# Pairing small matmuls on TensorE: two quads' first filter products side by side, and two bias rows side by side

## The chip, the cores and the metric

The kernel runs on one core of one Trainium2 chip. The metric is the device time of one launch in microseconds (us). Before the change three runs took 1849.31, 1851.30 and 1852.76 us, median 1851.3.

## The reference, cut to what matters

A graph network of two layers on 50,000 nodes and 50,000 edges, 128 channels, all float32.

```python
h = jnp.maximum(_layernorm(x), 0.0)                            # all nodes
# layer 0, on h: edge filter, message, sum per target, MLP
ef = shifted_softplus(basis @ Wf1 + bf1) @ Wf2 + bf2           # per edge
messages = (h @ W_lin.T)[senders] * ef
agg = segment_sum(messages, receivers)
x = x + shifted_softplus(agg @ Wm1 + bm1) @ Wm2 + bm2
# layer 1, on the normed new x
h = jnp.maximum(_layernorm(x), 0.0)
x = x + (h @ W_self.T + b_self) + segment_mean(h[dst] @ W_neigh.T + b_neigh, src)
```

The basis has 50 functions per edge, so `basis @ Wf1` contracts over 50 rows. In layer 0 the node features are fetched by `src` and the messages are summed per `dst`; `dst` is sorted.

## The kernel before, in words

The rows are cut into 98 quads of 512 (four tiles of 128). After a preparation of about 0.22 ms (positions of the edges in bins) comes the main stage, which the change touches: a software pipeline written out by hand. Step s works on quad s-1, s-2, ... s-18 in different phases, and every engine (and the queues of SP and POOL) walks through its own `step` function in program order; semaphores tie them together. `over_steps` runs 116 steps, in loops of four. `even` and `odd` are the parity of s and its opposite, used to pick one of two buffers. A last stage sums rows per source and writes the output; it isn't touched.

The edge side, in step s on TensorE (PE): `filter_up` (`basis @ Wf1` of quad s, 50 rows, 512 columns, into bank `u_ps`), `product(... proj ...)` (`h @ W_lin.T` of quad s-2 into `proj_ps`), `product(... filt ...)` (filter 2 of quad s-1 into `filt_ps`, with a bias row), `turn(xn ...)` (a transpose of four tiles). The node side: `block_sums` (messages summed with one-hot matrices, 64 rows each, the two halves of the array alternating), `mlp` (with a bias row), `edge_rows` (also 64 rows each), `nu` (L1151), `neigh`, `turn(nxn ...)`, and `self` (with a bias row). `self`, `mlp` and `neigh` share bank `node_ps`, so each of them waits until VectorE (DVE) has read the one before: `ys` (L904) reads self, `x` (L897) reads mlp, `h1s` (L910) reads neigh.

A bias row is a matmul of 3 rows by 512 columns in bf16 (three bf16 parts that add up to the float32 bias), which opens the accumulation of a bank; the four float32 matmuls of `product` then add to it. A float32 matmul call shows as two records in the trace.

The bases lie at partitions 0 to 49 for even quads and 64 to 113 for odd quads (`BASIS_AT`), and ScalarE (ACT) makes them for two quads at once, in even steps only (`make_basis`, L998 and L1002).

Names in the rows: `hT` and `nhT` are transposed features copied out of PSUM by ACT (L1036), `efb` is filter 2 copied by ACT, `msgw` the message (DVE, L870), `aggs` the block sums copied by ACT (L1036), `hot` and `hotT` one-hot matrices (DVE, L882 and L917), `comb` the normed nodes. `wf` stands for wf1 (L1105) and wf2 (L1092), `wm` for wm1 and wm2.

SP's queue issues in each step: four `win` loads, two `dst_keys` loads (they wait until DVE has written `hotT`), four `hwin` loads, the stores of messages, of `h1s`, of `ys`, the load of `nx`, and in even steps two `ew` loads. The store of `h1s` of quad s-13 is waited for by the DVE write of `h1s` two quads on, since `h1s` has two buffers. The store of `ys` ends at quad 60; later ones are kept in SBUF.

Of the kernel before, what the change touches and what calls it, by code (L numbers as in the profile page):

```python
# [9 lines left out]
P = 128  # L10
# [7 lines left out]
BASIS = 50  # L18
BASIS_AT = (0, 64)
TILES = QUADS * QT  # L20
HALF = P // 2
# [130 lines left out]
def gnn_kernel(nc, ins, out_dram):  # L152
# [5 lines left out]
    with ExitStack() as ctx:  # L158
# [456 lines left out]
        with nc.If(unfit == 0), ExitStack() as fast:  # L615
# [9 lines left out]
            with ExitStack() as sems:  # L625
# [40 lines left out]
                u_ps, turn_ps, proj_ps, filt_ps, _, _, nu_ps, node_ps = bank  # L666
# [146 lines left out]
                def _(dve):  # L813
# [113 lines left out]
                    def step(s, even, odd, pair, slot, late):  # L927
                        if there(s - 8):
                            one_hots(s - 8, even)
                        if there(s - 17):  # L930
                            edge_hots(s - 17, odd)
                        if there(s - 12):
                            hidden_out(s - 12, even)
                        if there(s - 3):
                            message(s - 3, odd)
# [28 lines left out]
                        if there(s - 1):  # L964
                            mean_shift(s - 1, emv[:, odd, :, :], rstd[:], shift[:], e_rstd, e_shift)
                            soften(s - 1, u_ps[:], bf1_low, ln_out[:], su[:], e_softln, e_filter, e_soft)
# [24 lines left out]
                def _(act):  # L991
# [54 lines left out]
                    def step(s, even, odd, pair, slot, late):  # L1046
# [27 lines left out]
                        if there(s - 1):  # L1074
                            clamp(s - 1, u_ps[:], bf1_top, clampu[:], e_u, e_clamp)
                            exponential(s - 1, clampu[:], eu[:], e_clamp, e_exp)
# [7 lines left out]
                def _(pe):  # L1084
                    def product(q, ps, left, weights_, b, has_left, used, done):

                        pe.wait_ge(has_left, q + 1)
                        wait_used(pe, used, q, 1)
                        if b is not None:
                            nc.tensor.matmul(ps[:], ones3[0:3, :], bias3[0:3, b, :], start=True, stop=False)  # L1090
# [10 lines left out]
                    def filter_up(q, par, pair, slot):  # L1101
                        pe.wait_ge(basis_ready, pair + 1)
                        wait_used(pe, e_soft, q, 1)
                        at = BASIS_AT[par]
                        nc.tensor.matmul(u_ps[:], wf1[at:at + BASIS, :], basis[at:at + BASIS, slot, :], start=True, stop=True).then_inc(e_u, 1)  # L1105
# [24 lines left out]
                    def step(s, even, odd, pair, slot, late):  # L1130
                        if there(s - 11):
                            wait_used(pe, n_hn, s - 11, 1)
                            if at_first(s - 11, 1):
                                pe.wait_ge(n_x1, s - 10 + 1)
                            product(s - 11, self_ps, nhT, wself, 2, n_hT, n_y, n_self)
# [16 lines left out]
                        if there(s):  # L1152
                            filter_up(s, even, pair, slot)
# [1008 lines left out]
```

## Time and profile before

| | us |
|---|---|
| median of three runs | 1851.3 |
| the profiled execution, its own time | 1849.3 |
| its span | 1847.0 |
| PE busy | 1657.1 (90%) |
| DVE busy | 1480.1 (80%) |
| POOL busy | 1125.1 (61%) |
| ACT busy | 1087.4 (59%) |

The span is what lies between the first and the last instruction; 2.3 us of the execution's own time lie around it. Busy shares are averages over stages with different limits. The page's row of 40 slices shows PE at 9 of 10 or more from the eighth slice to the thirtieth, with a granted clock of 9 (full) there; that is the main stage. A busy PE is modelled from starts and is not PE at its peak, so the pace of its groups has to be read from the timeline. The timeline prints, for each group, its start, how long it was busy, the engine, the line, what it writes and reads, and in brackets the engine's idle time before it with what ended it.

### The profile page before, as it was taken

The page shows a single profiled execution, that of the slowest core. Times are in us where ns is not written, and L with a number is a line of the kernel's source. Part 1 is how long each engine was busy: PE and PEld are TensorE (multiplying, and loading weights), DVE is VectorE, ACT ScalarE, POOL GpSimd, SP SyncE. Part 2 cuts the span into 40 slices and gives each one's busy share as a digit, 9 for nine tenths or more (in the row PEclk, how much of TensorE's full clock was granted, in tenths as well). Part 3 has the DMA queues.
Part 4 walks back from the last instruction along what each step waited for, and adds up shares of the span by engine and source line. Part 5 has one row for each costly group of instructions (what it writes and reads, how often), then busy time and mean ns, then how long its engine had stood idle before and what let it go on. Part 6 is the DMA issues. An engine that isn't in the chain of part 4 may idle for free. (4 is left out here: it accounts for less than half of the span.)

```text
span 1847.0 us, 49790 instructions
## 1 busy us (share of the span) xinstructions
PE 1657.1 (90%) x13156; PEld 1264.9 (68%) x13156; DVE 1480.1 (80%) x4720; ACT 1087.4 (59%) x2615; POOL 1125.1 (61%) x938
## 2 busy tenths in 40 slices
PE   2649678999999999999999999999999738988997
PEld 1223246777777777777777777777777528888997
DVE  8998646888888888888888888888888517777886
ACT  1007577877777777777777777777764203333333
POOL 5980144366666666666666666667654545665776
PEclk9769869999999999999999999999999859999999
DMA  2000025677777777777777776667666538999886
GB/s 82 0 0 1 22 77 146 181 207 211 224 212 218 212 220 220 211 210 218 218 209 211 213 202 191 189 194 199 196 178 181 152 109 258 271 273 269 249 224 173
DMA packets 293579, 333.96 MB, mean 181 GB/s; under 512 B 42220, under 2 KB 233710, under 8 KB 293486
## 3 DMA queue, kind: packets, MB, share of 16 engines
q1 hardware_dynamic: 216654, 255.35, 48.0%
q0 software_dynamic: 25088, 51.83, 10.0%
q10 hardware_dynamic: 51744, 25.70, 4.7%
q8 instruction: 39, 0.64, 0.1%
q14 instruction: 54, 0.44, 0.1%
HBM read 212.96 MB, written 119.75 MB: 180 GB/s over the span
## 5 line engine op out<-in xcount | busy, mean ns | idle before, releaser
L787 POOL DMA_INDIRECT xg<-in_x,srcs x392 | 416.5, 1063 | 396.7 <-issue 332.5
L798 POOL DMA_INDIRECT row_table<-row_out,posq x392 | 387.8, 989 | 168.7 <-issue 115.3
L1263 PE MATMUL psum<-bin_rows,bin_hot 128*128 128x129 f32 x2352 | 293.6, 283 | 46.7 <-DVE bin_hot L1236 46.4
L1263 PEld LDWEIGHTS psum<-bin_rows,bin_hot 128*128 128x128 f32 x2352 | 277.8, 196 | 62.6 <-DVE bin_hot L1236 31.7
L1236 DVE TENSOR_TENSOR bin_hot<-iota,bin_rel 128x1536 f32<-128x1536 f32 x98 | 175.5, 1791 | 5.3
L1126 PE MATMUL psum<-hwin,hotT 64*128 64x128 f32 x2352 | 165.6, 290 | 15.6 <-DMA hwin<-h_table 14.5
L1126 PEld LDWEIGHTS psum<-hwin,hotT 64*128 64x128 f32 x2352 | 146.4, 196 | 28.1 <-issue 13.3
L1030 ACT ACTIVATE xn<-xg,shift,rstd 128x128 f32<-128x128 f32 x392 | 161.0, 495 | 0.0
L1114 PE MATMUL psum<-hot,win 64*128 64x128 f32 x2352 | 158.4, 281 | 2.6 <-DVE hot L882 2.6
L1114 PEld LDWEIGHTS psum<-hot,win 64*128 64x128 f32 x2352 | 139.5, 188 | 14.7 <-DVE hot L882 3.2
L1092 PEld LDWEIGHTS psum<-wneigh,nhT 128*128 128x128 f32 x784 | 95.9, 192 | 70.3 <-issue 70.0
L1105 PE MATMUL psum<-basis,wf 50*128 50x512 f32 x196 | 114.9, 667 | 26.5 <-DVE su L859 20.4
L1278 ACT ACTIVATE x<-psum,inverse 128x128 f32<-128x128 f32 x200 | 57.0, 368 | 133.6 <-DVE inverse L1246 133.6
L1036 ACT ACTIVATE nhT<-psum 128x512 f32<-128x512 f32 x98 | 58.5, 597 | 125.3 <-PE psum L1098 119.2
L569 ACT ACTIVATE psum<-psum,cols 128x196 f32<-128x196 f32 x130 | 51.1, 393 | 128.0 <-PE psum L544 128.0
L1007 ACT ACTIVATE nclamp<-psum,cols 128x512 f32<-128x512 f32 x98 | 67.3, 687 | 94.9 <-PE psum L1151 94.9
L1090 PE MATMUL psum<-bias,ones 3*128 3x512 bf16 x294 | 114.3, 389 | 9.3 <-DVE h1s L910 7.8
L1092 PE MATMUL psum<-wf,su 128*128 128x128 f32 x784 | 117.2, 294 | 0.0
L1092 PE MATMUL psum<-wm,nsu 128*128 128x128 f32 x784 | 115.0, 290 | 0.0
L1092 PEld LDWEIGHTS psum<-wf,su 128*128 128x128 f32 x784 | 98.1, 196 | 23.1 <-issue 23.1
L1092 PE MATMUL psum<-wself,nhT 128*128 128x128 f32 x784 | 113.5, 288 | 0.0
L1092 PE MATMUL psum<-wneigh,nhT 128*128 128x128 f32 x784 | 113.0, 287 | 0.0
(174 smaller groups left out, 3707.1 us busy)
## 6 DMA issues: line engine op xcount, KB each, us to landing
bin_rows<-row_table SPq DMA_DIRECT2D x196, 195.0 KB, 3.2
win<-msg_table SPq DMA_DIRECT2D x392, 96.8 KB
hwin<-h_table SPq DMA_DIRECT2D x392, 96.0 KB
msg_table<-msgw SPq DMA_DIRECT2D x98, 258.0 KB
nx<-in_x_nodes SPq DMA_DIRECT2D x98, 256.0 KB
h_table<-h1s SPq DMA_DIRECT2D x98, 256.0 KB
y_table<-ys SPq DMA_DIRECT2D x61, 256.0 KB
out<-xg ACTq DMA_DIRECT2D x50, 256.0 KB, 3.8
```

The costliest lines, as they stand in the source:

```text
L787: nc.gpsimd.indirect_dma_start(out=xg[:, par, t, :], out_offset=None, in_=ins["x"], in_offset=bass.IndirectOffsetOnAxis(ap=srcs[:, par, t: ...
L798: nc.gpsimd.indirect_dma_start(out=row_dram, out_offset=bass.IndirectOffsetOnAxis(ap=posq[:, par, t:t + 1], axis=0), in_=row_out[:, par, t ...
L1007: nc.scalar.activation(c, ups, ACT.Relu, bias=high, scale=-1.0).then_inc(done, 1)
L1030: last = nc.scalar.activation(out[:, t, :], source[:, t, :], ACT.Relu, bias=shift_[:, t:t + 1], scale=rstd_[:, t:t + 1])
L1036: nc.scalar.activation(out, ps, func).then_inc(done, 1)
L1090: nc.tensor.matmul(ps[:], ones3[0:3, :], bias3[0:3, b, :], start=True, stop=False)
L1092: last = nc.tensor.matmul(ps[:, t * P:(t + 1) * P], left[:, t * P:(t + 1) * P], weights_[:], start=(b is None), stop=(b is None or t == QT ...
L1105: nc.tensor.matmul(u_ps[:], wf1[at:at + BASIS, :], basis[at:at + BASIS, slot, :], start=True, stop=True).then_inc(e_u, 1)
L1114: last = nc.tensor.matmul(tile_ps(agg_at, 2 * g + h), win[half_of(h), par, g, w, 0:C], hot[half_of(h), par, g, w, :], start=(w == 0), stop ...
L1126: last = nc.tensor.matmul(tile_ps(rows_at, 2 * g + h), hotT[half_of(h), par, g, w, :], hwin[half_of(h), par, g, w, :], start=(w == 0), sto ...
L1236: nc.vector.tensor_tensor(bin_hot[:, par, :, :, :], iota4[:].rearrange("p (b n) -> p b n", b=2).unsqueeze(2).broadcast_to([P, 2, BTILES, B ...
L1263: last = nc.tensor.matmul(bank[2 * slot + b][:, h * MW:(h + 1) * MW], bin_hot[:, slot % 2, b, w, h * P:(h + 1) * P], bin_rows[:, slot, b, ...
```

## The change: what it does

1. `filter_up` runs in even steps only and issues both quads' first filter products behind each other: partitions 0 to 49 into bank `u_even`, 64 to 113 into bank `u_odd`. Before, each step issued one, into the one bank `u_ps`. To free a bank, `proj_ps` and `filt_ps` become one bank (`edge_ps`).
2. The bias row of `self` moves from the start of the next step to a place beside the bias row of filter 2. It reads partitions 64 to 66 of the same constants (`third` is 1 there too now), the other one partitions 0 to 2. Its wait for `h1s` (`n_hn`) moves along.
3. Since filter 2 now shares its bank with the projection, the projection is issued earlier (behind `edge_rows`), and its reader, the message, goes ahead of `h1s` and `hotT` on DVE. The bias row of filter 2 gets a wait for the message.

```diff
-                u_ps, turn_ps, proj_ps, filt_ps, _, _, nu_ps, node_ps = bank
+                u_even, turn_ps, edge_ps, u_odd, _, _, nu_ps, node_ps = bank
+                u_of = (u_even, u_odd)
+                proj_ps = filt_ps = edge_ps
...
+                        if there(s - 3):
+                            message(s - 3, odd)
+                        if there(s - 12):
+                            hidden_out(s - 12, even)
                         if there(s - 17):
                             edge_hots(s - 17, odd)
-                        if there(s - 12):
-                            hidden_out(s - 12, even)
-                        if there(s - 3):
-                            message(s - 3, odd)
...
                         wait_used(pe, e_soft, q, 1)
-                        at = BASIS_AT[par]
-                        nc.tensor.matmul(u_ps[:], wf1[at:at + BASIS, :], basis[at:at + BASIS, slot, :], start=True, stop=True).then_inc(e_u, 1)
+                        for par, at in enumerate(BASIS_AT):
+                            nc.tensor.matmul(u_of[par][:], wf1[at:at + BASIS, :], basis[at:at + BASIS, slot, :], start=True, stop=True).then_inc(e_u, 1)
...
                         if there(s - 11):
-                            wait_used(pe, n_hn, s - 11, 1)
...
-                            product(s - 11, self_ps, nhT, wself, 2, n_hT, n_y, n_self)
+                            product(s - 11, self_ps, nhT, wself, 2, n_hT, n_y, n_self, biased=True)
...
+                        if there(s - 2):
+                            pe.wait_ge(e_filter_sb, s - 2 + 1)
+                            product(s - 2, proj_ps, hT, wlin, None, e_hT, e_msg, e_proj)
...
-                        if there(s):
-                            filter_up(s, even, pair, slot)
+                        if even == 0 and there(s):
+                            filter_up(s, pair, slot)
...
-                        if there(s - 2):
-                            product(s - 2, proj_ps, hT, wlin, None, e_hT, e_msg, e_proj)
+                        if there(s - 10):
+                            wait_used(pe, n_hn, s - 10, 1)
...
                         if there(s - 1):
-                            product(s - 1, filt_ps, su, wf2, 0, e_soft, e_filter_sb, e_filter)
+                            wait_used(pe, e_filter_sb, s - 1, 1)
+                            wait_used(pe, e_msg, s - 1, 1)
+                            bias_row(filt_ps, 0, 0)
+                        if there(s - 10):
+                            bias_row(self_ps, 2, HALF)
+                        if there(s - 1):
+                            product(s - 1, filt_ps, su, wf2, 0, e_soft, e_filter_sb, e_filter, biased=True)
...
-    consts[:, 3 * P:3 * P + 3] = np.arange(P)[:, None] == np.arange(3)
+    consts[:, 3 * P:3 * P + 3] = np.arange(P)[:, None] % HALF == np.arange(3)
```

What stands on TensorE between the self bias row of one step and the next filter product, in the steady loop before (one step, from the block sums on; the bias row of self is the one ahead of `wself`):

```order
L1114 MATMUL psum<-hot,win 128x128 x12
L1090 MATMUL psum<-bias,ones 128x512
L1092 MATMUL psum<-wm,nsu 128x128 x4
L1126 MATMUL psum<-hwin,hotT 128x128 x12
L1151 MATMUL psum<-aggs,wm 128x512
L1105 MATMUL psum<-basis,wf 128x512
L1092 MATMUL psum<-wneigh,nhT 128x128 x4
L1098 MATMUL psum<-ident,comb 128x128 x4
L1092 MATMUL psum<-wlin,hT 128x128 x4
L1090 MATMUL psum<-bias,ones 128x512
L1092 MATMUL psum<-wf,su 128x128 x4
L1098 MATMUL psum<-ident,xn 128x128 x4
```

And on TensorE now, an even step (line numbers of the changed kernel; L1088 is the bias row, L1112 the pair):

```order
L1121 MATMUL psum<-hot,win 128x128 x12
L1088 MATMUL psum<-bias,ones 128x512
L1098 MATMUL psum<-wm,nsu 128x128 x4
L1133 MATMUL psum<-hwin,hotT 128x128 x12
L1098 MATMUL psum<-wlin,hT 128x128 x4
L1158 MATMUL psum<-aggs,wm 128x512
L1112 MATMUL psum<-basis,wf 128x512 x2
L1098 MATMUL psum<-wneigh,nhT 128x128 x4
L1104 MATMUL psum<-ident,comb 128x128 x4
L1088 MATMUL psum<-bias,ones 128x512 x2
L1098 MATMUL psum<-wf,su 128x128 x4
L1104 MATMUL psum<-ident,xn 128x128 x4
```

An odd step has the same rows without L1112. The two bias rows stand together behind the transpose of `comb`, and `wself` of the next step follows the transpose of `xn` with nothing between them.

On VectorE, the piece behind the nodes' statistics, before:

```order
L826 BN_AGGR nmv<-nstats 128x2 x4
L882 TENSOR_TENSOR hot<-iota,rel 128x768
L917 TENSOR_TENSOR hotT<-dst_keys,reach 128x768
L910 TENSOR_TENSOR h1s<-psum,bneigh 128x512
L870 TENSOR_TENSOR msgw<-psum,efb 128x4x128
```

And now:

```order
L828 BN_AGGR nmv<-nstats 128x2 x4
L884 TENSOR_TENSOR hot<-iota,rel 128x768
L872 TENSOR_TENSOR msgw<-psum,efb 128x4x128
L912 TENSOR_TENSOR h1s<-psum,bneigh 128x512
L919 TENSOR_TENSOR hotT<-dst_keys,reach 128x768
```

The message moved from the end of the four to the second place, and `hotT` went last. ACT, POOL and SP issue the same instructions in the same order as before.

## Rows read from the trace of the kernel before

**Rows 1.** Stretch: us, busy PE, PEld, DVE, ACT, POOL (xcount), PEclk, DMA share, GB/s.
```profile
370.70:1363.40 992.70, 992.70 (x8344) 752.38 (x8343) 854.63 (x3413) 746.20 (x1621) 665.51 (x644) 1.00 0.72 209
```
**Rows 2.** Timeline of PE: start, busy us, engine, line, operation; one early step.
```profile
382.92 1.12 PE L1105 MATMUL psum<-basis,wf 50*128 50x512 f32 x2
```
**Rows 3.** Timeline of PE, one whole step in the middle.
```profile
811.90 1.12 PE L1105 MATMUL psum<-basis,wf 50*128 50x512 f32 x2
812.95 1.16 PE L1092 MATMUL psum<-wneigh,nhT 128*128 128x128 f32 x8
813.95 0.60 PE L1098 MATMUL psum<-ident,comb 128*128 128x128 f32 x4
814.38 1.06 PE L1092 MATMUL psum<-wlin,hT 128*128 128x128 f32 x8
815.37 0.38 PE L1090 MATMUL psum<-bias,ones 3*128 3x512 bf16 x1
815.69 1.16 PE L1092 MATMUL psum<-wf,su 128*128 128x128 f32 x8
816.68 0.60 PE L1098 MATMUL psum<-ident,xn 128*128 128x128 f32 x4
817.21 0.39 PE L1090 MATMUL psum<-bias,ones 3*128 3x512 bf16 x1
817.53 1.16 PE L1092 MATMUL psum<-wself,nhT 128*128 128x128 f32 x8
818.62 1.61 PE L1114 MATMUL psum<-hot,win 64*128 64x128 f32 x24
820.16 0.39 PE L1090 MATMUL psum<-bias,ones 3*128 3x512 bf16 x1
820.47 1.16 PE L1092 MATMUL psum<-wm,nsu 128*128 128x128 f32 x8
821.56 1.61 PE L1126 MATMUL psum<-hwin,hotT 64*128 64x128 f32 x24
823.10 1.12 PE L1151 MATMUL psum<-aggs,wm 128*128 128x512 f32 x2
```
**Rows 4.** Timeline of DVE: a self read, and what follows at the next neigh read.
```profile
806.47 0.69 DVE L904 TENSOR_TENSOR ys<-psum,x 128x512 f32<-128x512 f32 x1 [0.59 <-PE psum L1092]
813.08 0.96 DVE L917 TENSOR_TENSOR hotT<-dst_keys,reach 128x768 f32<-128x768 int32 x1
814.15 0.69 DVE L910 TENSOR_TENSOR h1s<-psum,bneigh 128x512 f32<-128x512 f32 x1
```
**Rows 5.** Timeline behind the full stage: a bias row that waits for h1s.
```profile
1397.96 0.69 DVE L910 TENSOR_TENSOR h1s<-psum,bneigh 128x512 f32<-128x512 f32 x1 [0.68 <-DMA h_table<-h1s]
1398.70 0.38 PE L1090 MATMUL psum<-bias,ones 3*128 3x512 bf16 x1 [1.43 <-DVE h1s L910]
```
**Rows 6.** Timeline of ACT: from the nodes' transpose to the block sums.
```profile
802.41 0.60 ACT L1036 ACTIVATE nhT<-psum 128x512 f32<-128x512 f32 x1 [1.48 <-PE psum L1098]
808.02 0.60 ACT L1036 ACTIVATE aggs<-psum 128x512 f32<-128x512 f32 x1
```
**Rows 7.** Timeline of SP's queue over two steps.
```profile
814.26 1.12 SPq L739 DMA_DIRECT2D dst_keys<-in_dst_halves  x2
819.56 0.39 SPq L706 DMA_DIRECT2D h_table<-h1s  x1
821.98 1.28 SPq L695 DMA_DIRECT2D ew<-in_ew_pairs  x2
824.16 2.43 SPq L731 DMA_DIRECT2D win<-msg_table  x4
826.84 1.12 SPq L739 DMA_DIRECT2D dst_keys<-in_dst_halves  x2
833.36 0.33 SPq L716 DMA_DIRECT2D y_table<-ys  x1
```
**Rows 8.** Timeline of SP's queue: the store that the h1s of rows 5 waited for.
```profile
1394.21 0.40 SPq L706 DMA_DIRECT2D h_table<-h1s  x1
```

More of the change, by code:

```diff
@@ L965, in step @@
                             mean_shift(s - 1, emv[:, odd, :, :], rstd[:], shift[:], e_rstd, e_shift)
-                            soften(s - 1, u_ps[:], bf1_low, ln_out[:], su[:], e_softln, e_filter, e_soft)
+                            soften(s - 1, u_of[odd][:], bf1_low, ln_out[:], su[:], e_softln, e_filter, e_soft)
                         if there(s - 9):
@@ L1074, in step @@
                         if there(s - 1):
-                            clamp(s - 1, u_ps[:], bf1_top, clampu[:], e_u, e_clamp)
+                            clamp(s - 1, u_of[odd][:], bf1_top, clampu[:], e_u, e_clamp)
                             exponential(s - 1, clampu[:], eu[:], e_clamp, e_exp)
@@ L1084, in _, with bias_row, product @@
                 def _(pe):
-                    def product(q, ps, left, weights_, b, has_left, used, done):
+                    def bias_row(ps, b, at):
+                        nc.tensor.matmul(ps[:], ones3[at:at + 3, :], bias3[at:at + 3, b, :], start=True, stop=False)
+                    def product(q, ps, left, weights_, b, has_left, used, done, biased=False):
                         pe.wait_ge(has_left, q + 1)
-                        wait_used(pe, used, q, 1)
-                        if b is not None:
-                            nc.tensor.matmul(ps[:], ones3[0:3, :], bias3[0:3, b, :], start=True, stop=False)
+                        if not biased:
+                            wait_used(pe, used, q, 1)
+                            if b is not None:
+                                bias_row(ps, b, 0)
                         for t in range(QT):
@@ L1099, in turn, with filter_up @@
                         last.then_inc(done, 1)
-                    def filter_up(q, par, pair, slot):
+                    def filter_up(q, pair, slot):
                         pe.wait_ge(basis_ready, pair + 1)
                         wait_used(pe, e_soft, q, 1)
-                        at = BASIS_AT[par]
-                        nc.tensor.matmul(u_ps[:], wf1[at:at + BASIS, :], basis[at:at + BASIS, slot, :], start=True, stop=True).then_inc(e_u, 1)
+                        for par, at in enumerate(BASIS_AT):
+                            nc.tensor.matmul(u_of[par][:], wf1[at:at + BASIS, :], basis[at:at + BASIS, slot, :], start=True, stop=True).then_inc(e_u, 1)
                     def block_sums(j, par):
@@ L1131, in step @@
                         if there(s - 11):
-                            wait_used(pe, n_hn, s - 11, 1)
-                            if at_first(s - 11, 1):
-                                pe.wait_ge(n_x1, s - 10 + 1)
-                            product(s - 11, self_ps, nhT, wself, 2, n_hT, n_y, n_self)
+                            product(s - 11, self_ps, nhT, wself, 2, n_hT, n_y, n_self, biased=True)
                         if there(s - 8):
@@ L1165, in step @@
                             turn(nxn, n_turned)
-                        if there(s - 2):
-                            product(s - 2, proj_ps, hT, wlin, None, e_hT, e_msg, e_proj)
+                        if there(s - 10):
+                            wait_used(pe, n_hn, s - 10, 1)
+                            if at_first(s - 10, 1):
+                                pe.wait_ge(n_x1, s - 9 + 1)
                         if there(s - 1):
-                            product(s - 1, filt_ps, su, wf2, 0, e_soft, e_filter_sb, e_filter)
+                            wait_used(pe, e_filter_sb, s - 1, 1)
[5 more added lines that the diff above has]
+                            product(s - 1, filt_ps, su, wf2, 0, e_soft, e_filter_sb, e_filter, biased=True)
                             pe.wait_ge(e_norm, s - 1 + 1)
```

## The prediction

> **What bounds the kernel now.** I read the busy time by stretch first. In the full stage PE is busy for all of its 992.7 us at granted clock 1.00, DVE for 86%, ACT for 75%, POOL for 67% [rows 1]. Nothing but PE can set the pace there. The timeline gives it: the filter's first product starts at 382.92 and again at 811.90, 35 steps later, 12.257 us a step [rows 2, 3]. So the stage holds 992.7 / 12.257 = 81 steps, and what one step gains on PE counts 81 times, until another engine or a wait takes over.
>
> Second, what a step on PE consists of. From start to start in rows 3: filter product 1.05, neigh 1.00, transpose of comb 0.43, projection 0.99, bias 0.32, filter 2 0.99, transpose of xn 0.53, bias 0.32, self 1.09, block sums 1.54, bias 0.31, mlp 1.09, edge rows 1.54, nu 1.05. Equal groups differ by their neighbours. Eight records of 128 columns take 1.09 between two groups of another row count, 0.99 or 1.00 with one such neighbour; a transpose takes 0.43 or 0.53. Each change between 128, 64 (or 50) and 3 rows thus costs 0.10 on either side, 0.20 in all. Plain prices: eight records 0.89, transpose 0.43, a 512-column float32 product 0.85. A bias row costs 0.32 itself and 0.10 on each side, 0.52 where its neighbours would otherwise follow each other.
>
> **What the change takes off PE.** The self bias row leaves its place: the transpose of xn goes to 0.43 and self to 0.99, and 0.32 goes: 0.52 less. In odd steps there is no filter product: nu becomes 0.85, neigh 0.89, and 1.05 goes.
> The projection moves between edge rows (64) and nu (128): it is then 0.99, nu loses its leading 0.10, and comb's transpose, now ahead of a bias row, goes to 0.53. That is even.
>
> Do the pairs run beside each other? The kernel has the pattern already: block sums issue 24 records of 128 columns, the two array halves in turn, in 1.54 us, 0.064 each, while a product's eight take 0.89, 0.111 each [rows 3]. So matmuls on different halves overlap almost fully, with both float32 records. I price the second of a pair at 0.01, and at its full stream at the other end: 0.85 for a filter product, 0.21 for a bias row (0.32 less one side). The Trainium skill ("TensorE: Matmul & The Clock Gate", Part 3, the mechanism) says the same with about 4 ns per further tile. Its page "TensorEngine Tiling (Array Packing)", key properties, speaks against moving small matmuls at will: a change of tiling mode drains the engine. Rows 3 agree, with the 0.10 a side; by it a pair saves only where it removes a change of mode, which both edits do.
>
> New PE work, even step: self 0.99, block sums 1.54, bias 0.32, mlp 1.09, edge rows 1.54, projection 0.99, nu 0.95, pair 1.06, neigh 1.00, comb 0.53, bias pair 0.33, filter 2 0.99, xn 0.43 = 11.76. Odd: less 1.06, 0.10 and 0.11 = 10.49. Mean 11.13 against 12.26.
>
> **What the change adds: the wait for h1s.** The bias pair waits for h1s, which reads neigh. Before, projection, bias, filter 2 and the transpose of xn (2.8 us) lay between; now only comb's transpose. h1s starts 0.20 behind comb's start (814.15 against 813.95) [rows 3, 4] and takes 0.69. A bias row that really waits for it starts 0.05 after its end [rows 5]. So the pair starts 0.94 behind comb's start, where PE is ready at 0.53: PE waits 0.41 in every step. Behind it stand filter 2, the transpose and self, so all of it is on the path. Steps: 12.17 and 10.90.
> For that DVE must be ready. Chain from ys to h1s: ys at 806.47, hotT at 813.08, 6.61; the message now stands there instead, 0.61 (0.69 less the overlap of about 0.08), so h1s can start 7.22 behind ys [rows 4]. From h1s back to ys over PE: 0.74, bias pair 0.33, filter 2 0.99, xn 0.43, and 1.10 from self's start to ys (806.47 is 1.20 behind self's start by the same distance as before, less 0.10) = 3.59. This new loop takes 10.81; it fits below 10.90 by a hair, and in the even step with room. Message and filter bias: the projection starts 2.5 to 3.5 us ahead of the bias pair and DVE takes the message on its way, no further cost. The message needs `efb`, which ACT has copied before the projection as before.
>
> **ACT in the step without a filter product.** From nhT to aggs ACT needs 5.61 without a gap when it makes a basis (802.41 to 808.02) [rows 6], and nhT starts 0.05 (as in rows 5) after comb's 0.60 [rows 3]. The basis falls in the stretch that begins in an odd step. So aggs starts 6.26 and is done 6.91 behind comb's start (0.60 and 0.05). PE needs it ahead of the edge rows (the wait `n_aggT`): 0.94 + 0.33 + 0.99 + 0.43 + 0.99 + 1.54 + 0.32 + 1.09 = 6.63 behind it. PE waits 0.28, once in two steps. If h1s comes later, this wait shrinks by as much.
>
> Two steps: 12.17 + 10.90 + 0.28 = 23.35, 11.68 a step, 0.58 less than now. 81 x 0.58 = 47 us.
>
> **SP's queue.** An even step's issues, with the ew loads, run without a gap from 814.26 to 826.84, 12.58. An odd one's are 6.52 to the store of ys (826.84 to 833.36), its 0.33, at least the 0.9 that stands between an end (821.98 + 1.28) and a first win load (824.16), and 2.68 to the next keys: 10.43 [rows 7]. Sum 23.0 of 23.35 while ys is stored. The store of h1s is issued 5.30 behind the keys, and an h1s that waits for its store starts 3.75 after the issue (1397.96 less 1394.21) [rows 5, 8]. With h1s (0.62), hotT (0.96) and 0.2 to the keys this closes a loop of 0.62 + 0.96 + 0.2 + 5.30 + 3.75 = 10.8 a step. It too fits by a hair where the even stretch leads to the odd one (about 10.9), and the sources vary by tenths. I take 0.05 a step for it and DVE's loop, an estimate between 0 and the 0.3 of a queue that always comes late: 4 us back.
>
> **Outside the full stage.** In the few steps ahead of it without edge rows the new loop of about 10.8 stands against less PE work than now in the full stage: no gain, up to 2 us lost. The first ten steps wait for gathers and ACT; odd ones lose a filter product, and filter 2 then waits for the message: -3 to +2 us. Behind the stage self waits for h1s already [rows 5]: nothing. I take 0.
>
> **Sum.** The profiled execution took 1849.3 us (span 1847.0 and 2.3 around it): 1849.3 - 47 + 4 = 1806. That execution lies 2.0 below the median of the three runs, within their spread of 3.5; I leave the number as it is.
>
> **Rivals.**
> A, *another queue takes over*: SP's 23.0, DVE's 10.8 and the store's 10.8 are all within 0.3 of the new step, and jitter doesn't average out when three loops are that near; the PE-only trace shows nothing of it because PE hides 1.5 us of slack. Then 11.9 to 12.0 a step: 1849.3 - 81 x 0.3 = about 1825. For it: DMA share 0.72, which goes to 0.76. Against: every loop has its room in every second step.
> B, *the pairs run one behind the other*, so that the filter pair costs 0.85 more in two steps and the bias pair 0.21 more in each: 0.64 a step, less the 0.14 that ACT's wait gives back; 81 x (0.58 - 0.50) = 6 us gained, 1843. Against: block sums.
> C, *h1s is not late for PE*: no wait of 0.41. Then ACT and the 10.8 loops bound it at about 11.5: 1849.3 - 61 = 1788. Against: rows 5 show the very wait.
> D, *slower*: message and h1s are now both ahead of PE's bias pair, on an engine that works in order. Were DVE's message or h1s held up (by a late `win` load ahead of the one-hots, or by the store), PE would stand still with it each step. The price is 81 us per us of delay; the gain on PE is 1.13 less 0.41 less 0.14, so from 0.6 us more in every step the kernel is slower. At 0.9 it would be 1875. For it: DVE would be busy for 10.5 of 11.68 us (86% of 12.26). Against: its loop needs 10.8, not 12.3.
> E, *the change doesn't save at all*, since the filter product in odd steps was hidden by other waits: excluded in the full stage by PE's 992.7 of 992.7.
>
> **How the numbers follow.** Forecast 0.62, A 0.20, B 0.07, C 0.05, D 0.04, and 0.02 for no change. A measurement of this kernel tells 0.2% (3.7 us) from none. Forecast, A, C and most of B are faster: 0.93. Same 0.03, slower 0.04. The forecast's own range is 1796 to 1816 (ends: no jitter loss and 3 us gained ahead; 0.2 a step lost). With C's 1788 and A's worse end it is 1789 to 1832.
>
> **What would show it.** In the changed profile: pairs whose two records start together, a step pair of 23.3 to 23.6 on PE, twice 0.4 us idle before the bias rows laid to h1s, about 0.25 laid to aggs ahead of the edge rows in every second step, and SP's keys loads that no longer wait for hotT in one of two steps. The forecast is wrong if bias pairs start more than 1.1 us behind comb's start, if the second filter product starts when the first has ended, or if two steps take more than 23.9.

## The result: 4 us faster where 43 were forecast

The changed kernel takes 1845.9 us (median of 20 runs, 1838.8 to 1855.5), the kernel before on the same chip 1850.3 (20 runs, 1846.2 to 1856.3). The ratio is 0.9974, 95% interval 0.9963 to 0.9986. So it is faster by 0.26%, just above what can be told from no change, and outside the forecast's 1789 to 1832 (the forecast was 1849.3 - 47 + 4 = 1806). The profiled execution took 1848.5 us (span 1845.4), against 1849.3 before.

The page of the changed kernel, busy times of the engines:

```profile
PE 1570.5 (85%) x13156; PEld 1249.8 (68%) x13156; DVE 1470.3 (80%) x4720; ACT 1089.8 (59%) x2615; POOL 1108.5 (60%) x938
```

The same stretch as [rows 1], same columns (how long the stretch is, busy PE, PEld, DVE, ACT, POOL, the granted clock, DMA share, GB/s):

```profile
370.70:1363.40 992.70, 930.18 (x8501) 749.79 (x8500) 855.52 (x3463) 758.72 (x1647) 659.65 (x648) 1.00 0.74 211
```

PE was busy for all of it before; now it stands idle for 62.5 us there. It does more in the time (8501 records against 8344) and has 6% left over. The work went, and most of the time it took came back as waiting.

PE's timeline after, two steps (start, busy us, operation, idle before it and its releaser), to be laid beside [rows 3]:

```profile
801.27 1.05 PE L1098 MATMUL psum<-wneigh,nhT 128*128 128x128 f32 x8
802.16 0.60 PE L1104 MATMUL psum<-ident,comb 128*128 128x128 f32 x4
803.36 0.39 PE L1088 MATMUL psum<-bias,ones 3*128 3x512 bf16 x2 [0.59 <-DVE h1s L912]
803.67 1.16 PE L1098 MATMUL psum<-wf,su 128*128 128x128 f32 x8
804.67 0.60 PE L1104 MATMUL psum<-ident,xn 128*128 128x128 f32 x4
805.11 1.06 PE L1098 MATMUL psum<-wself,nhT 128*128 128x128 f32 x8
...
809.73 1.61 PE L1133 MATMUL psum<-hwin,hotT 64*128 64x128 f32 x24 [0.63 <-ACT aggs L1038]
...
813.22 1.13 PE L1112 MATMUL psum<-basis,wf 50*128 50x512 f32 x4
814.28 1.16 PE L1098 MATMUL psum<-wneigh,nhT 128*128 128x128 f32 x8
815.27 0.60 PE L1104 MATMUL psum<-ident,comb 128*128 128x128 f32 x4
816.22 0.39 PE L1088 MATMUL psum<-bias,ones 3*128 3x512 bf16 x2 [0.35 <-DVE h1s L912]
```

The prices that the prediction gives to PE's work are there. Two filter products (x4 records) take 1.06 from start to start (813.22 to 814.28), as one did; two bias rows 0.31 (803.36 to 803.67), as one did; neigh in the step without a filter product takes 0.89 (801.27 to 802.16). The waits before the bias pair and ahead of the edge rows are there too, at other sizes. SP's queue over the same time (start, issue us, what it moves), to be laid beside [rows 7]:

```profile
800.72 0.34 SPq L718 DMA_DIRECT2D y_table<-ys  x1
801.41 1.23 SPq L697 DMA_DIRECT2D ew<-in_ew_pairs  x2
803.82 2.44 SPq L733 DMA_DIRECT2D win<-msg_table  x4
806.61 1.12 SPq L741 DMA_DIRECT2D dst_keys<-in_dst_halves  x2
808.77 2.42 SPq L756 DMA_DIRECT2D hwin<-h_table  x4
811.54 0.35 SPq L713 DMA_DIRECT2D msg_table<-msgw  x1
812.15 0.39 SPq L708 DMA_DIRECT2D h_table<-h1s  x1
812.79 0.35 SPq L703 DMA_DIRECT2D nx<-in_x_nodes  x1
813.40 0.33 SPq L718 DMA_DIRECT2D y_table<-ys  x1
815.14 2.48 SPq L733 DMA_DIRECT2D win<-msg_table  x4
817.87 1.12 SPq L741 DMA_DIRECT2D dst_keys<-in_dst_halves  x2
...
824.43 0.34 SPq L718 DMA_DIRECT2D y_table<-ys  x1
```

Two steps, 23.71 us, and the queue is never at rest for a semaphore. (Rows with x2 or x4 include what stands between their issues.) Its waits of the profile (us, times, longest) from 500 to 900 us are one line:

```profile
SPq L81 <- DVE hotT L919: 0.8, 3, 0.3
```

Before, the same line read 7.8 us in 10 waits. From the store of ys to the first win load the queue takes 1.74 us (813.40 to 815.14), where the prediction had 0.33 + 0.9 = 1.23; over 400 to 920 us that gap behind the store's issue lies between 0.91 and 1.94. The gap is work: SP reads the start rows of the next win loads into registers there (L245). Its instructions from 500 to 900 us (shortest/median/longest, ns):

```profile
L245 SPq TENSOR_LOAD <-start_row x34: 296/380/1326, 501.9 to 899.1; - x34
```

In the steps without ew loads the gap less this read is 0.61 or 0.62 in 21 of 22 cases, so the read alone makes it long or short. SP's steps have a mean of 12.09 from 400 to 920 us, and so have PE's: in a steady loop all engines show the pace of the slowest, and only the waits tell which one it is. SP's own need is its step less its semaphore waits: 12.07 after, and 12.02 before (12.26 less 7.8 us in 33 steps). The full queue is a matter of the time while ys is stored, up to 1040 us: the 53 steps there take 12.07 us, and the 28 behind 11.89, where SP does wait for hotT again (18.7 us from 900 to 1366). What SP is late with shows in the waits of the other engines, 400 to 1300 us:

```profile
PE psum L1088 <- DVE h1s L912: 47.9, 74, 2.0
DVE rel L878 <- DMA win<-msg_table: 35.2, 31, 2.3
DVE h1s L912 <- DMA h_table<-h1s: 19.6, 26, 1.6
```

**Where the time went, by landmarks.** To compare all kernels I cut the run at four events that each has: the 17th and the 98th transpose of `xn` (81 steps apart, 991.5 us before), the end of the edge rows, the last matmul on the bins. These two transposes start at 387.70 and 1379.24 before, at 393.77 and 1366.29 after.

The table holds the start of the 17th transpose, the 81 steps, the stretch behind them to the last edge rows, and from there to the last bin matmul, for every kernel of this study but 1 and 2:

| kernel | ahead | 81 steps (one) | behind | rest |
|---|---|---|---|---|
| before | 387.7 | 991.5 (12.24) | 117.9 | 340.4 |
| after | 393.8 | 972.5 (12.01) | 130.4 | 339.3 |
| filter pair alone | 391.2 | 962.8 (11.89) | 128.4 | 341.8 |
| bias pair alone | 388.1 | 964.0 (11.90) | 120.1 | 342.4 |
| after, keys on ACT | 392.4 | 959.1 (11.84) | 115.9 | 339.9 |
| before, keys on ACT | 387.6 | 991.6 (12.24) | 115.2 | 342.1 |
| bias pair, keys on ACT | 393.6 | 962.3 (11.88) | 112.4 | 338.7 |
| filter pair, keys on ACT | 392.9 | 962.2 (11.88) | 116.6 | 342.2 |
| after, hotT ahead of h1s | 392.9 | 974.9 (12.04) | 118.6 | 342.9 |
| after, keys on ACT, neigh early | 388.3 | 940.7 (11.61) | 116.9 | 335.9 |
| after, neigh early | 385.6 | 981.4 (12.12) | 131.0 | 341.0 |
| before, one load more | 385.3 | 1060.4 (13.09) | 121.3 | 342.7 |

The change gained 19.0 us in the 81 steps, where 43 were forecast. It lost 6.1 ahead of them and 12.5 behind, where 0 was forecast. These three are what has to be explained: 24, 12.5 and 6. (Each row of the table is one profiled execution.)

### The profile page after: what moved, and what is told of

Read it like the earlier page. It is cut to its first block and busy times, and to the rows that moved or that the text cites. A ratio compares the mean times of both kernels' runs of the same rounds, so it can differ in the third digit from the quotient of the medians.

```text
span 1845.4 us, 49680 instructions
## 1 busy us (share of the span) xinstructions
PE 1570.5 (85%) x13156; PEld 1249.8 (68%) x13156; DVE 1470.3 (80%) x4720; ACT 1089.8 (59%) x2615; POOL 1108.5 (60%) x938
## 5 line engine op out<-in xcount | busy, mean ns | idle before, releaser
L789 POOL DMA_INDIRECT xg<-in_x,srcs x392 | 404.7, 1032 | 396.2 <-issue 333.4
L1278 PE MATMUL psum<-bin_rows,bin_hot 128*128 128x129 f32 x2352 | 289.9, 282 | 49.3 <-DVE bin_hot L1251 49.2
L1088 PE MATMUL psum<-bias,ones 3*128 3x512 bf16 x294 | 80.3, 388 | 82.1 <-DVE h1s L912 70.1
L1098 PE MATMUL psum<-wlin,hT 128*128 128x128 f32 x784 | 117.1, 294 | 13.3 <-ACT efb L1038 13.1
L912 DVE TENSOR_TENSOR h1s<-psum,bneigh 128x512 f32<-128x512 f32 x98 | 67.6, 690 | 70.5 <-DMA h_table<-h1s 42.3
L1098 PEld LDWEIGHTS psum<-wlin,hT 128*128 128x128 f32 x784 | 98.0, 196 | 27.3 <-ACT efb L1038 17.2
L1293 ACT ACTIVATE nx<-psum,inverse 128x128 f32<-128x128 f32 x192 | 54.9, 369 | 98.0 <-DVE inverse L1261 98.0
```

The costliest lines, as they stand in the source:

```text
L789: nc.gpsimd.indirect_dma_start(out=xg[:, par, t, :], out_offset=None, in_=ins["x"], in_offset=bass.IndirectOffsetOnAxis(ap=srcs[:, par, t: ...
L912: nc.vector.tensor_tensor(h1s[:, par, :, :], neigh_ps[:].rearrange("p (t c) -> p t c", t=QT), bneigh[:].unsqueeze(1).broadcast_to([P, QT, ...
L1088: nc.tensor.matmul(ps[:], ones3[at:at + 3, :], bias3[at:at + 3, b, :], start=True, stop=False)
L1278: last = nc.tensor.matmul(bank[2 * slot + b][:, h * MW:(h + 1) * MW], bin_hot[:, slot % 2, b, w, h * P:(h + 1) * P], bin_rows[:, slot, b, ...
L1293: last = nc.scalar.activation(of_slot(means, slot)[:, t, :], sums_of(slot)[:, t // 2, t % 2, 0:C], ACT.Identity, scale=inverse[:, slot, t ...
```

## The experiments

The theory after the result ("T-SP", in the expectations "theory SP"): SP's queue needs about 12.0 us a step, and hid behind PE's 12.26; with PE at 11.7 it sets the pace, and its lateness makes `win`, then `h1s`, then PE's bias pair late. The rival ("T-PE"): the two changed waits on PE, for h1s and for aggs, are simply larger than forecast, whatever SP does; the expectations call it "theory DVE", after the late h1s. Both can hold in part, and the steps of experiment 5 give each its share.

**1 and 2. Fewer issues on SP, by merged loads.** The two loads of `dst_keys` become one, and the two of `ew`; 1 is the changed kernel with it, 2 the kernel before.

```diff
-for h in range(2):
-    sp.dma_start(dst_keys[half_of(h), par, :], ins["dst_halves"][q, h, :].partition_broadcast(HALF)).then_inc(x_keys[par], 16)
+sp.dma_start(dst_keys[:, par, :],
+             ins["dst_halves"][q, :, :].unsqueeze(1).broadcast_to([2, HALF, 2 * P])).then_inc(x_keys[par], 16)
```

> The changed kernel, with the two dst_keys loads of a step issued as one DMA of 128 partitions and the two ew loads of a pair as one. Theory SP: the SP queue sets the pace of the changed kernel (24.0 us of issues in two steps, never idle). One DMA less a step and one more less every second step takes about 2 us off the 24, so the two steps fall from 24.0 to 23.4, which is where PE with its waits for h1s and aggs stands, and the time falls by about 81/2 x 0.6 = 24 us in the full stage and some more behind it: 1815 to 1825 us. Rival theory DVE: the late h1s on DVE (new order of message, h1s, hotT) is the cause and SP only looks full: the time stays within 5 us of 1846.

> The kernel before, with the same two merged loads. Control for the first: PE sets the pace at 12.257 us a step, so the full stage doesn't move. Both theories: within 4 us of 1850. If it falls by more, the merging has a gain of its own (fewer DMAs in flight), which must be taken off the first run's.

Measured: 2104.6 us, ratio 1.141 (1.138 to 1.143), and 1904.4, ratio 1.029 (1.027 to 1.031). Both expectations missed. The issue did get shorter (0.60 for the merged keys load, 1.12 for the two), but DVE and ACT wait for loads as they didn't before. Waits of 1, 600 to 1200 us (the 20 long ones are every second step's):

```profile
DVE rel L878 <- DMA win<-msg_table: 107.6, 20, 6.8
ACT junk L1000 <- DMA ew<-in_ew_pairs: 90.5, 20, 6.2
```

So this was no relief for SP but a new delay of loads (why was not tested), and it says nothing on either theory. SP had to be relieved with the same transfers.

**3 and 4. Each sibling alone.** 3 is the changed kernel with the self bias row back at its place ahead of self; 4 is the kernel before with the bias pair alone, so that `hotT` stays ahead of `h1s` and the projection stays between h1s and the pair.

```diff
 # 3, against the changed kernel
-product(s - 11, self_ps, nhT, wself, 2, n_hT, n_y, n_self, biased=True)
+wait_used(pe, n_hn, s - 11, 1)
...
+product(s - 11, self_ps, nhT, wself, 2, n_hT, n_y, n_self)
...
-    bias_row(self_ps, 2, HALF)
```
```diff
 # 4, against the kernel before
-product(s - 11, self_ps, nhT, wself, 2, n_hT, n_y, n_self)
+product(s - 11, self_ps, nhT, wself, 2, n_hT, n_y, n_self, biased=True)
...
+bias_row(filt_ps, 0, 0)
...
+bias_row(self_ps, 2, HALF)
```

> The change with the bias row of self put back at the start of the next step with its wait for h1s; the filter pair, the shared bank, the moved projection and the new DVE order stay. PE work alone is 11.63 us a step, with no wait for h1s. Theory SP: SP's 12.0 a step is above that, so the time is that of the full change, 1840 to 1850 us. Theory DVE: without the wait for h1s on PE's path the step falls to about 11.7 and the time to 1815 to 1825.

> The kernel before with the bias row of self beside that of filter 2 and nothing else: own banks for projection and filter 2, projection in its old place (between comb's transpose and the bias rows), DVE order as before. Here the projection covers most of the wait for h1s, so PE gets 0.5 us a step: 11.74. Theory SP: SP's 12.0 bounds it: 12.0 to 12.05 a step, about 1832 to 1838 us, unless the epilogue gives some back. Theory DVE: DVE's loop ys to h1s to bias pair to ys takes about 11.3, so it is not bound there: 11.75 a step, 1808 to 1815.

Measured: 1836.9, ratio 0.9934 (0.9914 to 0.9954), and 1822.9, ratio 0.9857 (0.9840 to 0.9874). Both times lie between what the two theories expected, so this pair decides nothing between them. But either half alone is better than both. The bias pair alone gains 27.5 of its 81 steps' 991.5 us, the filter pair alone 28.7, both together 19.0. By PE's work they should add: the bias pair saves 0.51 a step (12.257 to 11.75), and in 4 most steps measure 11.75 to 11.78, with others at 11.8 to 13.5 between them. The table also places a side cost: the 12.5 us behind the steps come with the filter pair's edits (128.4) and hardly with the bias pair's (120.1). Waits of 3 between 223 and 370 us; neither 4 nor the kernel before has such lines:

```profile
PE psum L1098 <- ACT efb L1038: 13.0, 14, 3.3
PE psum L1088 <- DVE msgw L872: 11.4, 8, 2.6
```

The projection now stands ahead of nu and waits for ACT's copy of the filter, and the filter's bias row waits for the message, since the two products share a bank. This doesn't show a loss yet: the kernel before and 4 wait for `su` in the same place, 20.4 and 20.6 us, where 3 waits 8.4.

**5 and 6. SP relieved by moving the keys loads to ACT's queue**, the same two transfers, issued behind the evacuation of aggs; 5 on the changed kernel, 6 on the kernel before.

```diff
-                        if there(s - 15):
-                            load_keys(s - 15, odd)          # on SP
...
                         if there(s - 9):
                             evacuate(s - 9, by_half(aggs[:]), tiles_ps(agg_at), n_agg, n_u, n_aggT)
+                        if there(s - 16):
+                            load_keys(s - 16, even)         # act.dma_start
```

> The changed kernel with the two dst_keys loads of each step issued by ACT's queue (behind aggs) and not by SP's; the transfers themselves stay as they are. It takes some 2 us of issues a step off SP, which then has about 10 us of work a step. Theory SP (SP's queue is the pace of the changed kernel): the step falls from 12.0 to the 11.68 of PE with its two waits, the wait of rel for the win load (35 us in all) disappears, and the time falls by 20 to 35 us, to 1812 to 1826. Theory DVE (the late h1s is the cause, whatever SP does): within 6 us of 1846. Both need ACT to have room: two issues of about 0.6 us a step beside 9.4 us of work.

> Control: the kernel before with the same move. PE sets the pace at 12.257 whatever SP does: within 4 us of the kernel before under both theories; slower only if ACT's two issues a step delay something that PE waits for.

Measured: 1819.9, ratio 0.9834 (0.9814 to 0.9855), and 1848.1, ratio 0.9983 (0.9971 to 0.9995). One edit is worth 26 us to the changed kernel and 2 or 3 to the one before: the change had made SP's queue a limit. The edit does two things at once. It makes SP's steps shorter, and it takes the keys loads, which wait for `hotT`, out of the way of the store of `h1s` behind them. PE's timeline of 5, where the prediction's terms can be read undisturbed:

```profile
800.76 1.61 PE L1132 MATMUL psum<-hwin,hotT 64*128 64x128 f32 x24 [0.36 <-ACT aggs L1029]
...
807.25 0.39 PE L1087 MATMUL psum<-bias,ones 3*128 3x512 bf16 x2 [0.35 <-DVE h1s L903]
...
824.35 1.61 PE L1132 MATMUL psum<-hwin,hotT 64*128 64x128 f32 x24 [0.43 <-ACT aggs L1029]
```

From edge rows to edge rows 23.59, with a wait for h1s in each step and one for aggs in every second, as forecast. And SP's waits of 5 over 500 to 900 us:

```profile
SPq L81 <- DVE ys L897: 38.1, 16, 3.0
SPq L81 <- DVE msgw L863: 1.2, 1, 1.2
```

SP now waits for the other engines, 39 us of 400, where it waited 0.8. The wait of `rel` for `win`, 35.2 us after, is gone. The gain of 5 has two parts by the table: 13.4 us in the 81 steps, and 14.5 behind them (2.7 in 6), where the keys load had stood waiting for `hotT` at the head of the queue. Something else comes up in its place: DVE waits 20.1 us (15 times, 400 to 1300 us) for the gathered `xg`, which it never did before or after; 7, 9 and 11 have the same wait (13.4, 12.9 and 18.0), 6 has 4.2. Why the gathers come late with the keys on ACT's queue was not tested.

**7 and 11. The same relief for each sibling alone**, to see whether SP costs them as much (edit as in 5, on 4 and on 3).

> The bias pair alone (projection and DVE order as before) with the keys loads on ACT's queue. Theory SP: the bias pair alone ran at 11.98 a step because of SP; freed of it, it goes to PE's 11.74: 20 us less in the full stage, 1803 to 1812. Theory DVE: no change from the 1823 of the bias pair alone.

> The filter pair alone (self bias row in its old place) with the keys loads on ACT's queue. Theory SP: freed of SP it goes from 11.94 to PE's 11.63 plus the wait for aggs in steps without a filter product (about 0.15 a step): 11.7 to 11.8, 1815 to 1825, and what the bias pair adds to it (the 1820 of both with the keys on ACT) is about nothing, since 0.50 of PE time is traded for 0.41 of waiting. Rival: the bias pair is worth its 0.5 a step: 1850 or more here would be needed, or at least 20 us above the 1820 of both.

Measured: 1820.1, ratio 0.9837 (0.9816 to 0.9858), and 1824.2, ratio 0.9860 (0.9835 to 0.9885). 7 is a miss: it gains 3 us on 4, not the 11 or more that were expected. In the steps, the relief gives the bias pair 1.7 us and the filter pair 0.6. That doesn't clear SP: from 500 to 900 us its queue waits 0.0 us in 4 and 0.7 in 3, and `rel` waits 19.3 and 46.6 us for `win` (400 to 1300 us), which in 7 and 11 is gone. Most second steps of 7 do come down to 11.77 to 11.89, but three steps of 13.3 to 14.4 and a later start (5.5 us) take it back. Both go with late gathers: in front of the longest step DVE stands 2.13 us for `xg` (to 459.88) and PE then 1.91 for h1s, and ahead of the steps it is 2.33 (to 373.21) and 3.40. 11 gains 13 us on 3, nearly all of it behind the steps.

**8. `hotT` ahead of `h1s` again on VectorE**, in the changed kernel, for the loss behind the steps.

```diff
+                        if there(s - 17):
+                            edge_hots(s - 17, odd)
                         if there(s - 12):
                             hidden_out(s - 12, even)
-                        if there(s - 17):
-                            edge_hots(s - 17, odd)
```

> The changed kernel with hotT put back ahead of h1s on DVE (hot, message, hotT, h1s). This opens the loop h1s, hotT, keys, SP's queue, store of h1s, next h1s: in the full stage and behind it the keys no longer come after h1s. It costs 0.87 of DVE ahead of h1s in the steps without a filter product. Theory SP and store loop: the stage behind the filter steps (from the last transpose of xn to the last edge rows 130 us, before 118) falls back to about 118 to 122; the full stage stays at 12.0 or gets up to 0.2 a step slower; in sum 1840 to 1850. Theory DVE (h1s late on DVE is what counts everywhere): the full stage gets slower by 0.4 a step, the time 1865 or more.

Measured: 1842.1, ratio 0.9948 (0.9930 to 0.9965), 3.8 better than the change and as expected. Behind the steps it returns to 118.6. Why, in three kinds of lines. DVE of the changed kernel there, then its SP queue, then DVE of 8 (start, busy us, idle before and its releaser):

```profile
1385.94 0.69 DVE L912 TENSOR_TENSOR h1s<-psum,bneigh 128x512 f32<-128x512 f32 x1 [2.18 <-DMA h_table<-h1s]
1386.55 0.95 DVE L919 TENSOR_TENSOR hotT<-dst_keys,reach 128x768 f32<-128x768 int32 x1
1396.36 0.69 DVE L912 TENSOR_TENSOR h1s<-psum,bneigh 128x512 f32<-128x512 f32 x1 [2.20 <-DMA h_table<-h1s]
```
```profile
1387.60 1.12 SPq L741 DMA_DIRECT2D dst_keys<-in_dst_halves  x2
1389.78 2.52 SPq L756 DMA_DIRECT2D hwin<-h_table  x4
1392.41 0.52 SPq L708 DMA_DIRECT2D h_table<-h1s  x1
```
```profile
1386.57 0.69 DVE L912 TENSOR_TENSOR h1s<-psum,bneigh 128x512 f32<-128x512 f32 x1 [0.45 <-DMA h_table<-h1s]
...
1395.58 0.68 DVE L912 TENSOR_TENSOR h1s<-psum,bneigh 128x512 f32<-128x512 f32 x1
```

h1s (0.61), hotT (0.95), 0.1 to the keys load, 4.81 to the store of h1s, 3.95 until h1s may be written again: a ring of 10.42 us. With hotT ahead the h1s starts lie 9.01 apart. In the 81 steps 8 gains nothing (12.04): the wait for `win` falls to 6.0 us, but `h1s` is later by hotT and PE waits 63.3 us for it. Its SP queue waits for nothing from 500 to 900 us, so opening the ring alone is no relief there.

**9 and 12. PE's wait for h1s taken away**: neigh goes ahead of nu, message and h1s ahead of `hot`, and ACT makes the row outputs ahead of `nclamp`. 9 has the keys on ACT's queue too, 12 has not.

```diff
+                        if there(s - 11):
+                            product(s - 11, neigh_ps, nhT, wneigh, None, n_hT, n_hn, n_neigh)   # moved up
                         if there(s - 8):
                             nc.tensor.matmul(nu_ps[:], wm1[:], aggs[:], start=True, stop=True).then_inc(n_u, 1)
...
+                        if there(s - 3):
+                            message(s - 3, odd)
+                        if there(s - 12):
+                            hidden_out(s - 12, even)
                         if there(s - 8):
                             one_hots(s - 8, even)
```

> The changed kernel with the keys loads on ACT's queue and a new order that takes away the wait for h1s: on PE neigh goes ahead of nu and the filter pair (behind the projection), on DVE message and h1s go ahead of hot, on ACT row_out goes ahead of nclamp. Theory (with SP relieved, the two waits on PE's path, h1s and aggs, are what is left): h1s no longer waited for; the aggs wait in every second step grows from 0.4 to about 0.8, so two steps go from 23.67 to about 23.1 and the time from 1820 to 1796 to 1806. Rival (POOL's 11 us of issues a step or DVE's 10.5 us of work bounds it now): the steps stay at 11.8 and the time at 1818 to 1822.

> The changed kernel with the new order of PE, DVE and ACT (neigh ahead of nu, message and h1s ahead of hot, row_out ahead of nclamp), and the keys loads left on SP. Theory SP: the wait for h1s goes, but SP's 12.0 a step stays: the full stage stays at 11.95 to 12.05; what can come back is the stretch behind the full stage and the surplus of 0.07 over the queue's pace, 1835 to 1843. Theory DVE (h1s late is the cause): 11.55 a step, 1800 to 1810.

Measured: 9 takes 1796.8, ratio 0.9719 (0.9698 to 0.9741), the best of all and better than both kernels; 12 takes 1847.9, ratio 0.9997 (0.9980 to 1.0013), no better than the kernel before. By T-PE the new order pays by itself; it pays nothing (5 us more than T-SP expected, too). Once SP is relieved it pays 23 us. So the queue has its part in the wait for h1s. PE's waits of 9, 400 to 1300 us:

```profile
PE psum L1132 <- ACT aggs L1029: 27.0, 29, 1.1
PE psum L1087 <- DVE h1s L903: 2.0, 3, 1.2
```

and of 12, where the new order does not take the wait away, since DVE itself now waits for the store of h1s, and PE still for h1s:

```profile
DVE h1s L912 <- DMA h_table<-h1s: 83.0, 68, 3.0
PE psum L1088 <- DVE h1s L912: 46.4, 52, 2.6
```

Part of that is the order itself and not the length of SP's steps. With `hot` between h1s and hotT the ring of experiment 8 takes in `hot` as well; DVE of 12:

```profile
813.92 0.69 DVE L912 TENSOR_TENSOR h1s<-psum,bneigh 128x512 f32<-128x512 f32 x1 [2.71 <-DMA h_table<-h1s]
...
825.58 0.69 DVE L912 TENSOR_TENSOR h1s<-psum,bneigh 128x512 f32<-128x512 f32 x1
```

That is 11.66 us, and SP waits 8.0 us for hotT from 500 to 900 us, where it waited 0.8. So 12 doesn't separate the full queue from the ring through it; both run over SP, and 9 relieves both.

**10. One load more on SP**, in the kernel before: a half of the keys a second time each step, into a tile that nothing reads. It waits for its own load of two quads before.

```diff
                         if there(s - 15):
                             load_keys(s - 15, odd)
+                            extra(s - 15, odd)      # sp.dma_start, 64 partitions
```

> The kernel before with one more issue on SP's queue in each step (a 64-partition load of the keys into a tile that nobody reads; output unchanged). Theory SP: the queue has 12.0 us of issues a step, 0.65 to 0.7 more make 12.7, above PE's 12.257, so PE starts to wait: the full stage gets about 0.45 a step slower, 81 x 0.45 = 36 us, time 1875 to 1890. Rival (SP has room of its own and only looks full since it waits in its issues): within 5 us of the kernel before.

Measured: 1919.7, ratio 1.038 (1.035 to 1.041), 72 us more, twice the 36 expected. SP's steps come to 13.8 us from 400 to 920 us, 1.5 above the kernel before, for a load that issues in 0.47 with 0.2 of gap before it. SP waits for no semaphore there, and `rel` waits 79.1 us for `win` (400 to 1300 us). The rest stands in one place, between the store of h1s and the load of nx in every fourth step. SP's queue of 10, then of the kernel before:

```profile
838.07 0.38 SPq L708 DMA_DIRECT2D h_table<-h1s  x1
842.35 0.37 SPq L703 DMA_DIRECT2D nx<-in_x_nodes  x1
```
```profile
844.08 0.39 SPq L706 DMA_DIRECT2D h_table<-h1s  x1
845.22 0.35 SPq L701 DMA_DIRECT2D nx<-in_x_nodes  x1
```

SP's branch back to the start of the loop of four steps (L110) stands there. SP has no instruction behind it for 2.7 to 4.2 us, 12 times in 10, and for about 0.24 in the kernel before: some 37 us more in all, which with the 36 expected come to 73, near the 69 of the table. So the added instructions bring a second cost; why the branch stalls stays open. It also weakens what 10 says of T-SP: 1.5 us a step on SP slow the kernel before down, as a queue with little room would have it, but the load by itself was not tested.

## Why the prediction was wrong, point by point

**Right: what PE does.** Both pairs run side by side at the price of one. [Rows 3] said so by the block sums, and the trace after has it: 1.06 and 0.31. The Trainium skill ("TensorEngine Tiling (Array Packing)", "Tiling Modes") says that a switch of mode drains the engine; the 0.10 a side held, since the transpose of xn, now without a bias row behind it, fell from 0.53 to 0.44. Rival B is out, E too: 9 gains 51 us in the 81 steps out of the same PE work.

**Right in kind, too small: PE's two waits.** They are where the prediction has them, so rival C is out. The prediction counts them from where PE would be ready (0.53 behind the start of comb's transpose, 1.09 behind that of mlp); the idle time in brackets counts from the modelled end of the busy time and is 0.07 less. In its own terms "PE waits 0.41 in every step" is 0.51 in the mean of the 81 steps of 5, where SP is relieved, and 0.70 in the changed kernel. "PE waits 0.28, once in two steps" is 0.40 for two steps in 5 and 0.29 in the changed kernel. PE's work comes to 900 us in both, where the forecast's 11.13 a step make 901. Most step pairs of 5 take 23.5 to 23.8 against the forecast 23.35. Without SP's 4 us the forecast for the 81 steps is 991.5 - 47 = 944.5, and 5 takes 959.1: 14.6 us are PE's side, 7.7 of them the wait for h1s, 5.4 that for aggs and 1.2 stand ahead of the projection. Why these waits are longer was not tested; the late gathers of 5 may have a part in it.

**Wrong, first: "Sum 23.0 of 23.35".** This is the step that failed, and with it the ring of the second point: with the keys loads off SP, which relieves both, 5 takes 1819.9, inside the range stated. I summed SP's queue from its smallest gaps: "at least the 0.9 that stands between an end" and a first win load went in as 0.9. That gap runs from 0.91 to 1.94, with the register read in it, and the queue needs 24.1 for two steps (2 x 12.07) while ys is stored, above PE's 23.35. The trace of before held it already: 12.26 less 7.8 us of waits in 33 steps is 12.02. I then took 0.05 a step for it, within 0 to 0.3; by 5 the loss is 13.4 us in 81 steps, 0.17 a step. It is the mechanism of rival A ("another queue takes over", 11.9 to 12.0 a step), which I held at 0.20, with its argument against ("every loop has its room in every second step") refuted: up to 1040 us SP hardly waits in either kind of step. A's own time, 1825, was missed as well, since it has nothing of what follows. Of the 24 us missing in the 81 steps, SP's 13.4 against the 4 forecast are 9.4, and the 14.6 above are the rest; so more than half of this part is not SP's. That moving the keys loads pays for the change and hardly before is shown by 5 against 6. How its 13.4 divide between the full queue and the ring through it isn't shown; nor is what sets the 11.89 of the last 28 steps.

The range was added up wrongly, too: 3 us gained ahead and no loss to jitter give 1799, and 0.2 a step lost 1818, where 1796 and 1816 stand. The result is outside by either.

The Trainium skill ("DMA: Bandwidth & Descriptors", "Issuing engines are not separate DMA queues") says that starting DMAs from more engines saves only the sequencer's time for starting them, "which is usually small relative to the DMA itself". Experiments 5 and 6 show when the second half misleads: moving two loads, 1.3 us of a queue of 12.1, was worth 26 us of this kernel, and 2 or 3 of the one where PE was the limit. Part of the 26 is the ring behind the stage, so it is not sequencer time alone.

**Wrong, second: "Behind the stage self waits for h1s already [rows 5]: nothing."** I had this ring (h1s, hotT, 0.2 to the keys, 5.30, 3.75, a loop of 10.8) but tested it only in the full stage. Behind it the steps were 9 to 10 us long before, so a ring of 10.4 is the limit there at once: 12.5 us, of which 8 shows 11.8 to be the order of hotT and h1s.

**Wrong, third: "-3 to +2" ahead.** It was 6.1, and only a part has a place. The fourteenth transpose of `xn` starts at 354.3 to 354.4 us in the four kernels without the filter pair's edits (before, 4, 6, 7), at 357.9 to 358.6 in the five that have them (after, 3, 5, 8, 11), and at 355.8 and 353.9 in 9 and 12, which have them with the neigh-early order. So 3.7 of the 6.1 come with these edits, and 2.4 arise in the three steps behind. Which of the edits costs it isn't shown. The waits for `efb` and the message are the obvious guess, but 12 waits 15.8 us for `efb` there and loses nothing, and before waits 20.4 us for `su` instead.

**Rival D** was half right in its mechanism: message and h1s held up by a late `win` is what the waits show, at some 0.2 us a step (0.70 less 0.51), not the 0.6 from which it decides.

## What to carry to other kernels

When an edit takes x from the engine that is the limit, price every other engine and queue by its mean time from start to start over many steps less its waits, and not by its issues and its smallest gaps: what waits for no semaphore for hundreds of us is full. Two improvements that each pay may not add; run the halves alone, and relieve the queue first, since the same new order was worth nothing without the relief (12) and 23 us with it (9). A reordering must be checked as a ring in every stage of the program, and above all in the shorter steps while the pipeline fills and drains.

## What the runs showed of the hardware

- One load that writes both halves of the partitions from a two-row source with a broadcast dimension issues in 0.60 us instead of 1.12 for two, but with it and the merged ew load the kernel takes 259 us more after (2104.6 against 1845.9) and 54 more before: engines then wait up to 6.8 us for a load.
- A DMA issued on ACT's queue stands beside an activation. In 5 (ACT's queue, then ACT):

```profile
799.83 0.51 ACTq L1042 DMA_DIRECT2D dst_keys<-in_dst_halves  x1
799.84 0.58 ACT L1029 ACTIVATE aggs<-psum 128x512 f32<-128x512 f32 x1
```

- Of SP's 12.1 us a step in the changed kernel (400 to 920 us) the issues take 6.8, two reads of addresses into registers 0.9 (0.10 to 1.33 each), other register, branch and semaphore instructions 1.5, and 2.9 lie between instructions. A sum of issue times says little of such a queue.
- The loop's branch on SP left SP without an instruction for about 0.24 us in the kernel before and for 2.7 to 4.2 us, every four steps, when one load and its wait were added to each step (10).
